# Hybrid SSM layer on eight cores: B products by ScalarE and TensorE, products with C in a ring of their own, convolution bias as a matmul, a rebuilt beginning, and every stage placed by a table

**Profiler page.** One profiled execution on the slowest core, in us unless ns is written; L12 is line 12 of the kernel. 1 busy time (PEld: TensorE's weight loads), 2 busy tenths in 40 slices (PEclk: granted clock), 3 DMA queues, 4 the chain that ended last, 5 costly groups with the idle time before them and its releaser, 6 DMA issues.

```text
span 4590.7 us, 90201 instructions; the slowest of 8 cores (4563.9 to 4590.7 us)
## 1 busy us (share of the span) xinstructions
PE 3484.2 (76%) x24354; PEld 2742.8 (60%) x24354; DVE 3416.4 (74%) x3766; ACT 2658.1 (58%) x4837; POOL 3352.3 (73%) x1681
## 2 busy tenths in 40 slices
PE   3166778777878778877888787887788778887776
PEld 2046656666666656656666665666666566566674
DVE  5038877778777877778777787778877787778883
ACT  3156666466655666556665656656665566655552
POOL 0238777777787777777778777877778777787993
PEclk8598999889999889998999899998899989988888
DMA  8835455544544455454654545445454545545452
GB/s 225 272 98 158 126 171 148 146 151 133 175 146 146 150 150 160 147 174 120 176 156 142 163 134 168 153 148 154 142 170 137 172 128 164 165 142 176 141 159 89
DMA packets 371284, 708.47 MB, mean 154 GB/s; under 512 B 41648, under 2 KB 79792, under 8 KB 363824
## 3 DMA queue, kind: packets, MB, share of 16 engines
q1 hardware_dynamic: 370800, 702.70, 51.1%
HBM read 649.85 MB, written 52.69 MB: 153 GB/s over the span
## 4 chain that ended last, share of the span: by engine, by line
PE 43%; issue 16%; DVE 13%; ACT 13%; POOL 7%; DMA 6%; DVEq 1%; ACTq 0%; SPq 0%; POOLq 0%
PE ps_y L863 11%; PE ps_s L838 9%; DVE s_ring L1235 5%; POOL s_ring L1093 3%; DVE s_ring L1245 3%; POOL s_ring L1085 3%; PE ps_a L773 2%; ACT s_xln L923 2%; PE ps_b L773 2%; PE ps_b L764 2%; PE ps_a L798 2%; PE ps_a L812 2%; PE ps_a L764 2%; PE ps_a L782 2%; PE ps_b L782 2%
## 5 line engine op out<-in xcount | busy, mean ns | idle before, releaser
L1093 POOL TENSOR_TENSOR s_ring<-s_ring 128x1024 f32<-128x1024 f32 x768 | 1809.2, 2363 | 883.6 <-ACT s_Hcar L1030 836.5
L1085 POOL TENSOR_TENSOR s_ring<-s_v,s_ring 128x1024 f32<-128x1024 f32 x640 | 1510.1, 2364 | 36.1 <-DVE s_v L1222 31.2
L1023 ACT ACTIVATE ps_s<-s_dt,s_Aneg 128x512 f32<-128x512 f32 x1280 | 864.8, 687 | 959.7 <-DVE s_ring L1245 944.8
L863 PE MATMUL ps_y<-s_ident,s_ring 128*128 128x128 f32 x8192 | 1176.1, 292 | 260.9 <-POOL s_ring L1093 258.3
L863 PEld LDWEIGHTS ps_y<-s_ident,s_ring 128*128 128x128 f32 x8192 | 1018.6, 152 | 357.9 <-issue 330.9
L1235 DVE TENSOR_TENSOR_SCAN s_ring<-ps_s,s_Hcar,s_ring 128x512 f32<-128x512 f32 x672 | 841.3, 1272 | 108.3 <-POOL s_ring L1085 107.7
L1235 DVE TENSOR_TENSOR_SCAN s_ring<-s_ring,s_Hcar,ps_s 128x512 f32<-128x512 f32 x672 | 842.9, 1266 | 65.5 <-PE ps_s L838 51.1
L838 PE MATMUL ps_s<-s_db,s_vt 128*128 128x128 f32 x6144 | 849.3, 290 | 48.6 <-DVE s_ring L1235 48.2
L838 PEld LDWEIGHTS ps_s<-s_db,s_vt 128*128 128x128 f32 x6144 | 807.1, 205 | 99.5 <-issue 75.8
L1235 DVE TENSOR_TENSOR_SCAN ps_s<-ps_s,s_Hcar,s_ring 128x512 f32<-128x512 f32 x448 | 557.4, 1276 | 37.0 <-POOL s_ring L1085 33.9
L1023 ACT ACTIVATE s_ring<-s_dt,s_Aneg 128x512 f32<-128x512 f32 x768 | 518.4, 714 | 4.0 <-PE ps_y L863 3.5
(11 more groups left out here) (182 smaller groups left out, 4539.1 us busy)
## 6 DMA issues: line engine op xcount, KB each, us to landing
s_ring<-bcr SPq DMA_DIRECT2D x1664, 256.0 KB, 4.0
s_w<-wlin_t SPq DMA_DIRECT2D x48, 1024.0 KB, 6.7
s_winx<-win_t SPq DMA_DIRECT2D x128, 256.0 KB, 4.1
s_winz<-win_t SPq DMA_DIRECT2D x128, 256.0 KB, 4.2
s_x<-x SPq DMA_DIRECT2D x32, 512.0 KB, 5.6
s_ring<-Win SPq DMA_DIRECT2D x8, 2048.0 KB, 17.3
park<-s_x SPq DMA_DIRECT2D x32, 512.0 KB, 3.4
s_dg<-cdiag SPq DMA_DIRECT2D x128, 128.0 KB, 2.8
```

Of the source, the lines that this page charges most:

```text
L863: last = pe.matmul(yblock(tb, jj), WT(s, jj)[:, 128 * tb:128 * (tb + 1)], s_ident[:, :], is_transpose=True, start=False, stop=(n == NST - ...
L1023: act.activation(to, tile(s_dt[p % 2], jj), AF.Exp, scale=s_Aneg[:, a:a + 1]).then_inc(sem[k], 1)
L1085: pool.tensor_tensor(W(s), pair(s_v[p % 2], 0), both(BB(bnum(c, p, n))), ALU.mult).then_inc(sem[k], 1)
L1093: pool.tensor_tensor(W(s), W(s), both(CB(s)), ALU.mult).then_inc(sem[k], 1)
```

**Timings so far.**

| what | value |
|---|---|
| time, median of 3 runs | 4592.39 us (4591.17 to 4593.97) |
| span of the profiled execution, slowest core | 4590.7 us |
| spans of the eight cores | 4563.9 to 4590.7 us |
| mean granted TensorE clock of the cores | 0.901 to 0.907 |
| PE busy | 3484.2 us (76%) |
| DVE busy | 3416.4 us (74%) |
| POOL busy | 3352.3 us (73%) |
| ACT busy | 2658.1 us (58%) |
| DMA | 708.47 MB, mean 154 GB/s |
| chain that ended last | PE 43%, issue 16%, DVE 13%, ACT 13%, POOL 7%, DMA 6% |

**Task.**

```python
x = x + attn_a(layernorm(x))          # x_proj = x @ B_w.T; h = A*h + x_proj over 4096 tokens; y = h @ C_w.T + x*D
x = x + ffn(layernorm(x))             # x @ (ternary(weight) * scale).T, 1024 x 1024
x = x + attn_b(layernorm(x))          # below
x = x + ffn(layernorm(x))             # the same ffn

def attn_b(x):                        # D_INNER 2048, D_STATE 16, DT_RANK 64, D_CONV 4
    x_branch, z_branch = split(x @ W_in)
    x_conv = silu(conv1d(x_branch, conv_w) + conv_b)       # depthwise, 4 taps over tokens
    dt_low, Bm, Cm = split(x_conv @ W_x)
    dt = sigmoid(dt_low @ W_dt + b_dt) * 0.099 + 0.001
    # for each token t, channel d and state n:
    #   h = exp(dt*A[d,n])*h + (dt*x_conv)[d]*Bm[n];   y[d] = sum over n of h*Cm[n]
    y = (y + x_conv * D_param) * silu(z_branch)
    return y @ W_out
```

**Change tried.**

- KIND has eight steps of a new kind A in place of six P. In an A step ScalarE multiplies the transposed v by a column of B (`ab`, four activations of 128x256 for the two tiles), and TensorE transposes the product into PSUM (`pb`, eight transposes). GpSimd forms 8 of 16 B products (10 before) and 13 of 16 C products (12 before); VectorE forms 3 of 16 C products (4 before). The diagonals of B (`db`) are gone.
- The C products go to a ring Z of three slots. A W slot is free when its scan, product and carry have been read, and GpSimd's C product no longer waits for the carry copy `cc`. For R steps the carry is copied by VectorE (`cd`).
- The convolution bias is three rows of bf16 added by a fifth matmul; the ScalarE pass `ci` is gone. The inverse square root of the norms is a power on GpSimd, and the small steps of the norms move from VectorE to GpSimd and ScalarE.
- In the beginning the first chunk takes its weights from the converted tiles in SBUF instead of from DRAM. Five of twelve weight blocks (2 MB each, stored as 1 MB) are converted ahead of the first step and seven during the first chunk, in the area of s_x. s_xw now lies in the second half of s_yg.
- Every stage has a place of its own in a table: formulas give a key, and SHIFT (strings of two characters a stage, left out here) adds a correction to it.

```diff
-NW, NBB, NCB = 5, 3, 4
+NW, NZ, NBB, NCB, NVB = 5, 3, 3, 4, 2
...
-KIND = "GRPGPRPGPRPGPGRG"
-BPE = [n for n in range(NST) if KIND[n] in "PQ"]
+KIND = "GARAGAGARAGAGARA"
+BACT = [n for n in range(NST) if KIND[n] == "A"]
 BPOOL = [n for n in range(NST) if KIND[n] in "GR"]
-CDVE = [n for n in range(NST) if KIND[n] in "QR"]
+CDVE = [n for n in range(NST) if KIND[n] == "R"]
+CARD = CDVE
...
+AREA = {0: "V", 1: "V", 2: "A", 3: "B", 4: "V", 5: "X", 6: "X", 7: "X", 8: "X", 9: "X", 10: "X", 11: "X"}
+DEST = {0: "0", 1: "1", 2: "0", 3: "1"}
+DEST.update({4: "D", 5: "2", 6: "2", 7: "2", 8: "2", 9: "2", 10: "2", 11: "2"})
+FRONT = {'t': 36.0, 't0': 36.0, 'heavy': 80.875, 'heavy0': 72.5, 'xi': 2.5, 'sqa': 1.625, 'lag': 2.0, 'xp': 0.1, 'xs': 0.375, 'hab': 2.5, 'ya': 0.5,
...
+STEP = {'bB': 5.95, 'gb': 2.44, 'ab': 1.75, 'pb': 0.91, 'bC': 1.9, 'e': 0.945, 'c': -0.48, 'cc': 0.71, 'z': 1.39, 'zs': 2.715}
...
+SHIFT = [
...
+def step_stages(tl, i, c, p, n, nch, o):
+
+    kind = KIND[n]
+    if kind in "GR":
+        put(tl, i - o["bB"], ("bB", c, p, n))
+        put(tl, i - o["gb"], ("gb", c, p, n))
+    else:
+        g = max(i - o["ab"], i - n - PAIR["dm"] + PAIR["dms"] + PAIR["ve"] + 0.01)
+        put(tl, g, ("ab", c, p, n, 0), ("ab", c, p, n, 1))
+        put(tl, max(i - o["pb"], g + 0.02), ("pb", c, p, n, 0), ("pb", c, p, n, 1))
+    put(tl, i - o["bC"], ("bC", c, p, n))
+    for jj in range(2):
+        put(tl, i - o["e"] + 0.32 * jj, ("e", c, p, n, jj))
+        put(tl, i + 0.5 * jj, ("s", c, p, n, jj))
+        if kind == "R":
+            put(tl, max(i + o["c"] + 0.5 * jj, i + 0.502), ("c", c, p, n, jj))
+    if c + 1 < nch:
+        put(tl, i + (0.501 if n in CARD else o["cc"]), ("cd" if n in CARD else "cc", c, p, n))
+    if kind != "R":
+        put(tl, i + o["z"], ("z", c, p, n))
+    put(tl, i + o["zs"], ("zs", c, p, n))
+
+
+def order(nch):
+    tl = []
+    e = max(front_stages(tl, 0, BEGIN["t"], BEGIN) + 0.5, BEGIN["heavy"])
+    weights_stages(tl, BEGIN["t"], e, START)
+    heavy_stages(tl, 0, e, BEGIN)
+    for c in range(nch):
...
+def placed(tl, nch):
+
+    seen, moved = Counter(), []
+    for key, i, st in tl:
+        c = chunk_of(st)
+        shift = SHIFT[0 if c == 0 else 1 if c == 1 else 3 if c == nch - 1 else 2]
+        n = seen[c]
+        seen[c] += 1
+        if shift:
+            key += (DIGITS.index(shift[2 * n]) * 64 + DIGITS.index(shift[2 * n + 1]) - 2048) / 16.0
+        moved.append((key, i, st))
+    return moved
 
 
...
-    s_ring = sb("s_ring", [128, (2 * NW + NBB + NCB) * TC], F32)
+    s_ring = sb("s_ring", [128, (2 * (NW + NZ) + NBB + NCB) * TC], F32)
...
+    s_vs = sb("s_v", [128, (6 + 2 * NVB) * TC], F32)
+    s_bts = [sb("s_bt%d" % i, [128, NST * NB], F32) for i in range(2)]
...
+    Z = lambda s: pair(s_ring, NW + s % NZ)
+    ZT = lambda s, jj: tile(s_ring, 2 * (NW + s % NZ) + jj)
...
-    emptied = lambda s, jj: ("c" if step(s)[2] in CDVE else "s",) + step(s) + (jj,)
+    emptied = lambda s, jj: [of for of in ([("c",) + step(s) + (jj,), ("cd",) + step(s)] if step(s)[2] in CDVE else [("s",) + step(s) + (jj,)]) if of in done]
+    emptied_w = lambda s: [of for of in (("s",) + step(s) + (1,) if step(s)[2] in CDVE else ("z",) + step(s), carry(s)) if of in done]
+    carry = lambda s: (("cd" if step(s)[2] in CARD else "cc"),) + step(s)
...
                         if i < NBB:
 
-                            sp.wait_ge(*after("wc", 11))
+                            for at in "AB":
+                                sp.wait_ge(*after("wc", last_in(AREA, at)))
+                            sp.wait_ge(*after("ws", last_in(DEST, "1")))
...
                     elif k == "ix":
                         _, c, j = st
                         ps = bank_for(st)
-                        pe.wait_ge(*after("wx", c, j))
+                        pe.wait_ge(*(after("wx", c, j) if c else after("wc", j // 4)))
                         pe.wait_ge(*after("te", c, "C", NB - 1))
+                        w = s_wx[j % 2][:, :] if c else dest[DEST[j // 4]][:, KD * 128 * (j % 4):KD * 128 * (j % 4 + 1)]
                         for i in range(KD):
...
                         pe.wait_ge(*after("xb", c, j))
                         for i in range(4):
-                            last = pe.matmul(ps[:, :], s_dg[j % 2][:, 128 * i:128 * (i + 1)], s_xbs[j % 2][:, i:TC + i], start=(i == 0), stop=(i == 3))
+                            last = pe.matmul(ps[:, :], w[:, 128 * i:128 * (i + 1)], s_xbs[j % 2][:, i:TC + i], start=(i == 0), stop=False)
+                        last = pe.matmul(ps[:, :], s_cb[:, 128 * j:128 * (j + 1)], s_one[DTR:DTR + 3, 0:1].broadcast_to([3, TC]), start=False, stop=True)
...
-                        pe.wait_ge(*after("ve", c, p, jj))
-                        pe.wait_ge(*after("db", c, BPE.index(n), 1))
+                        pe.wait_ge(*after("ab", c, p, n, 1))
                         if s >= 2:
-                            pe.wait_ge(*after(*emptied(s - 2, jj)))
+                            for of in emptied(s - 2, jj):
+                                pe.wait_ge(*after(*of))
                         for tb in range(NB):
-                            last = pe.matmul(SLOT(s, jj)[:, 128 * tb:128 * (tb + 1)], s_vt[:, TC * jj + 128 * tb:TC * jj + 128 * (tb + 1)],
-                                             tile(s_db, BPE.index(n))[:, 128 * tb:128 * (tb + 1)], start=True, stop=True)
+                            last = pe.matmul(SLOT(s, jj)[:, 128 * tb:128 * (tb + 1)], VB(anum(c, p, n))[:, 256 * tb + 128 * jj:256 * tb + 128 * (jj + 1)],
+                                             s_ident[:, :], is_transpose=True, start=True, stop=True)
...
                         for jj in range(2):
                             for tb in range(NB):
-                                last = pe.matmul(yblock(tb, jj), WT(s, jj)[:, 128 * tb:128 * (tb + 1)], s_ident[:, :], is_transpose=True,
+                                last = pe.matmul(yblock(tb, jj), ZT(s, jj)[:, 128 * tb:128 * (tb + 1)], s_ident[:, :], is_transpose=True,
...
-                    elif k == "ci":
-                        _, c, j = st
-                        act.wait_ge(*after("ct", c, j))
-                        act.activation(BANK[bank["cv", c, j]][:, :], BANK[bank["cv", c, j]][:, :], AF.Identity, bias=s_cbh[:, j:j + 1], scale=s_konst[:, 2:3]).then_inc(sem[k], 1)
...
+                    elif k == "ab":
+
+                        _, c, p, n, q = st
+                        i = anum(c, p, n)
                         act.wait_ge(*after("be", c))
-                        if c:
-                            act.wait_ge(*after("pb", c - 1, NP - 1, BPE[i], 1))
+                        for jj in range(2):
+                            act.wait_ge(*after("ve", c, p, jj))
+                        if i >= NVB:
+                            act.wait_ge(*after("pb", *astep(i - NVB), 1))
                         for tb in (2 * q, 2 * q + 1):
-                            last = act.activation(s_db[:, TC * i + 128 * tb:TC * i + 128 * (tb + 1)], s_ident[:, :], AF.Copy,
-                                                  scale=s_bt[:, 32 * tb + BPE[i]:32 * tb + BPE[i] + 1])
+                            last = act.activation(VB(i)[:, 256 * tb:256 * (tb + 1)], s_vt[:, 256 * tb:256 * (tb + 1)], AF.Copy,
+                                                  scale=s_bts[c % 2][:, NST * tb + n:NST * tb + n + 1])
...
+                        pool.tensor_tensor(stat(w, 6), stat(w, 5), s_power[:, :], ALU.pow).then_inc(sem[k], 1)
...
                         pool.wait_ge(*after("s", c, p, n, 1))
-                        if c + 1 < NCH:
-                            pool.wait_ge(*after("cc", c, p, n))
-                        pool.tensor_tensor(W(s), W(s), both(CB(s)), ALU.mult).then_inc(sem[k], 1)
+                        if s >= NZ:
+                            pool.wait_ge(*after("zs", *step(s - NZ)))
+                        pool.tensor_tensor(Z(s), W(s), both(CB(s)), ALU.mult).then_inc(sem[k], 1)
...
+                    elif k == "cd":
+                        _, c, p, n = st
+                        a = 2 * (NST * p + n)
+                        v.wait_ge(*after("s", c, p, n, 1))
+                        v.tensor_copy(s_Hcar[:, a:a + 2], (pair(ps_s, step_no(c, p, n) % 2) if n in CDVE else W(step_no(c, p, n)))[:, :, TC - 1]).then_inc(sem[k], 1)
                     elif k == "c":
 
                         _, c, p, n, jj = st
                         s = step_no(c, p, n)
                         v.wait_ge(*after("bC", c, p, n))
                         v.wait_ge(*after("s", c, p, n, jj))
-                        if c + 1 < NCH:
-                            v.wait_ge(*after("cc", c, p, n))
-                        v.tensor_mul(WT(s, jj), SLOT(s, jj), CB(s)).then_inc(sem[k], 1)
+                        if s >= NZ:
+                            v.wait_ge(*after("zs", *step(s - NZ)))
...
```

(137 more changed lines are left out.)

769 lines of the change are left out of this document (385 added, 384 removed).

**Estimate beforehand.** No engine is full: the order of waits among four in-order engines sets the time, with a floor near VectorE's load. Beginning 100 us, VectorE's lighter load 85 and standing still 200 make 385 us less, about 4205 us, range 4020 to 4420.

**After the run.** The edit saved 18.1% of the run time.

The changed kernel takes 3763.57 us (median of five runs) against 4593.97 us for the kernel before, timed beside it. The ratio is 0.8186 with a 95% interval of 0.817 to 0.8202, so 830 us or 18% less.

What follows compares the result with a forecast made beforehand.

Steps and rivals of the forecast that it cites:

- What the beginning gives: Beginning, bound by DMA: seven blocks of 3 MB leave it, 67 us, and with weights from SBUF about 100 us.
- The loads: Busy time per engine after the change: ScalarE 3390 us, VectorE and TensorE 3200 to 3320, GpSimd 3220, about even.
- 85 us for VectorE's lighter load: VectorE: a quarter of the C products leaves it, which was to give 85 us.
- ScalarE's load: ScalarE: 2048 new activations at 0.49 us, 1000 us, less about 270 us for dropped passes, so 3390 us busy.
- the 200 us expected back from VectorE's standing still: Steady chunks: of about 900 us that VectorE stands still, 200 us come back from freer rings and new places.
- the 945 us: ScalarE's wait for a PSUM slot, 945 us, which the new work can fill.
- The wait of 837 us ahead of GpSimd's C product: GpSimd's wait for the carry copy, 837 us, which ends but was mostly hiding the scan before it.
- The rival: ScalarE, then fullest, delivers decays late behind new activations; its 730 us land half on the path, 4770 us; slower 0.08.

**Why the prediction was right on the direction and wrong on the size.**

**The main cause.** The kernel went from 4594 to 3764 us chiefly because its four engines stopped waiting for each other inside the steady chunks. In the seven chunks after the first, VectorE stood still for 763 us before the change and for 292 us after it, which is 471 of the 830 us. It comes from fine places of the stages, on buffers that are released early enough to allow them, as two runs show. With everything of the changed kernel kept and the places alone rounded to half a step (a step is 3.4 us; no stage moved by more than four places in an engine's order), it took 4097 us, 334 us more. With the C product written in place again in five slots, at the same places, it took 4338 us, 541 to 574 us more, as GpSimd's B product then waited 646 us for transposes. The two losses overlap and are not to be added.

**What the beginning gives** was foreseen at 100 us, from seven blocks of weights that leave it. The first scan starts at 195.7 us and not at 311.5 us, 116 us earlier. The step holds. The first chunk, which now converts those seven blocks on the side, became 48 us shorter all the same.

**The loads** were mostly foreseen. VectorE was forecast near 3320 us and has 3208, GpSimd 3220 and has 3262, TensorE some 260 us less and has 307 less. The term in the sum, 85 us for VectorE's lighter load, was too small: 187 us of its busy time left the seven chunks. C products are 77 us of it (297.7 to 220.7 us in the seven chunks), less 21 us for the new carry copies. The term that the prediction had no number for is larger: the small steps of the norms, 94 operations on 128x4 values, kept VectorE busy for 103 us in those chunks, up to 2.3 us each, and they went to GpSimd and ScalarE. Most of that time was no work either: such an operation took at most 0.16 us where no wide GpSimd operation held it back (the section on the hardware has the rows).

**ScalarE's load was sized too high**, 3390 us against 3108. The 2048 new activations of 128x256 were priced at 0.49 us each, 1000 us. One lasts 501 ns, but they overlap each other and take 893 us, 107 us less than was priced. Activations of different kinds overlap too: the times of the single groups exceed the engine's busy time by 236 us before and by 364 us after, another 128 us. And passes that got their scale and bias as numbers in the instruction instead of from an SBUF column became shorter, which the prediction did not count: the tanh of the convolution from 768 to 590 ns, the dt pass from 778 to 590 ns. The Trainium skill, page "ScalarE: Activation LUTs", section "What ACT_TABLE_LOAD costs", says that each operand given by a pointer to a column adds about 93 ns, and that activations back to back overlap by as much; the trace agrees, with 178 ns for the two such operands of the tanh.

**The step that failed is the 200 us expected back from VectorE's standing still.** It was a good fifth of about 900 us, a fraction that no row gave. The seven later chunks alone gave 471 us. Over all eight, VectorE's standing still fell from 875 to 376 us, 499 us and not 200, and its busy time by 207 us and not 85; with the 116 us of the beginning (100 foreseen) and 8 us at the end that is the whole 830 us. So some 300 of the 445 us that the sum missed are this one term. The rows had said that waits and not loads set the pace: an engine at 61% (ScalarE) stood 945 us for a PSUM slot held by VectorE's C product, and VectorE stood 184 us for dt and 97 us for the gate's tanh from that same engine. Such waits, in which the least loaded engine delays a fuller one, are not load, and a new order took out most of them here. How much of them would go could not be read from the rows. Looking back, VectorE's 2745 us of busy time in the seven chunks is 90% of the 3037 us that they take now, where it was 79%, and GpSimd, the fullest engine there, has 2797 us, 92%; at the half-step places the same work filled only 83% and 84% of 3347 us.

**How far the single parts go.** In the kernel before, the C product of the R steps (4 of 16) directly behind its scan, with the carry copied by VectorE, gave 174 us by itself: 4420 us. ScalarE's wait for the slot fell from 960 to 382 us, though its wait for scans ahead of the carry copies that it kept rose from 134 to 351 us. The same stage placed late in the changed kernel cost 123 us. The prediction named the 945 us only as room for new work; it should have been a term. The wait of 837 us ahead of GpSimd's C product was read as mostly hiding the scan before it. Whether it did stays open: with a ring of two slots and no wait for the carry the kernel before took 4567 us, only 21 us less, but there GpSimd stood 201 us for the scan and 570 us for transposes that held the two slots, a wait that the run itself brought in. In the changed kernel the same dependence is worth 174 us: with eight slots in place, whose largest new wait is that for the carry (376 us), it took 3938 us.

**The rival** was that ScalarE, with the new products, would deliver decays late, at 4770 us. It did not: scans waited 70 us for PSUM decays in the seven chunks. Putting the products back on TensorE made the kernel slower, 3899 us, with TensorE at 90%. So the move was worth 136 us here, and it is a minor cause.

**What stays open.** The gain can't be cut into a sum of parts. Hand-placed parts in the kernel before did not add up: with the early C product, an early B product and a ring of two slots together it took 4593 us, where the early C product alone took 4420. A three-slot ring in the kernel before was not tried. Nor was a run without any of the table's corrections, so 334 us is what rounding to half a step costs, and not the worth of the whole table.

**What to carry to other kernels.**

Where several in-order engines are each busy for 75 to 80% and none is full, add up the waits of the least loaded engine too: what it stands for can be a place or a buffer release and not work, and what is behind it in its queue reaches the fuller engines late. Don't count such a wait at its full length: here 578 us less of it gave 174 us. Release a buffer by its last reader and not by the end of the chain (a result ring of its own, a carry copied by the engine that made it), and place the stages finely on top of that: the tight order here lost 541 to 574 us without the early release, and 334 us with places rounded to half a step. What the ring gives to a loose order was tried with two slots alone, where it brought 21 us. Forecast such a change with a range that reaches down towards the busy time of the fullest engine, and not as a small share of the idle time; how near to the floor an order comes (here 92% of the stretch, and 84% with rounded places) is known only from runs.

**What the runs showed of the hardware.**

- TensorE's granted clock rose as it stood less: over the seven chunks 0.92 at 79% busy before, 0.96 at 87% after, 0.95 at 81% with the same work at half-step places, and 0.99 at 94% with the B products back on TensorE, where a share of 1 is the level of 2.4 GHz. In that last kernel the 8192 transposes into ps_y took 1074 us instead of 1122. The Trainium skill, page "TensorE: Matmul & The Clock Gate", section "What's actually happening", says that the gate follows how busy the engine has lately been; the trace agrees. It is one reason why TensorE's addition cost 349 us and not 580.
- A VectorE operation on 128x4 values, with both inputs in SBUF, took between 129 ns and 2.3 us. These are the steps of one kind in the kernel before (min/median/max in ns, then first and last start):

```profile
L1163 DVE SCALAR_TENSOR_TENSOR s_stA<-s_stA x8: 154/924/2075, 42.2 to 3687.9; 128x4 f32<-128x4 f32 x8
L1163 DVE SCALAR_TENSOR_TENSOR s_stB<-s_stB x8: 162/2208/2219, 83.4 to 3757.2; 128x4 f32<-128x4 f32 x8
```

  The kernel before has 120 such operations on the slowest core. All 74 that took over 0.2 us ran beside a wide GpSimd operation for at least 97% of their time and ended within 23 ns of the end of one (a product of 2.36 us, or in the beginning a cast of 3.6 us). Of the 46 that took at most 164 ns, 38 ran beside none, and 8 started before a product or within 37 ns of its start. So VectorE was held until GpSimd's product was done. The Trainium skill, page "GPSIMD Engine Reference", section "Key points", says that GpSimd shares its SBUF interfaces with VectorE, with contention for VectorE's instructions with two SBUF inputs; the trace agrees, with the ends of those 74 operations. The scans, with one input in PSUM, show none of it (1.25 to 1.29 us).
- A power of 128x4 values took GpSimd 1.04 us, and its products of 128x1024 from f32 stay at 2.36 to 2.37 us in all kernels run.
- One late stage can pass through the queue that issues loads. With GpSimd's B product two steps later that queue stood 1722 us for it (741 us before), and VectorE, which doesn't use those rows, waited 185 us for rows queued behind them.
